# Macaron layer in fp32: moving the splits of the down-projection weights and of the latent weights between steps, and dropping GpSimd's waits

**Profile.** One profiled execution on the slowest core, in us unless ns is written; L12 is line 12 of the kernel. 1 busy time (PEld: TensorE's weight loads), 2 busy tenths in 40 slices (PEclk: granted clock), 3 DMA queues, 4 the chain that ended last, 5 costly groups with the idle time before them and its releaser, 6 DMA issues.

```text
span 2267.3 us, 39607 instructions
## 1 busy us (share of the span) xinstructions
PE 2231.6 (98%) x12188; PEld 1898.2 (84%) x12188; DVE 1561.1 (69%) x3539; ACT 933.1 (41%) x2313; POOL 576.6 (25%) x642
## 2 busy tenths in 40 slices
PE   8989999999999999999999999999999999999998
PEld 7978888888888888887788988888888888888887
DVE  7656666676666666667787666666666666666677
ACT  6543333443343333343365533333333333333334
POOL 5322222112221222212154332222222222222212
PEclk9999999999999999999999999999999999999999
DMA  4023333332333333333422223333332333333221
GB/s 159 17 76 109 112 112 107 108 97 77 83 94 112 108 112 112 103 117 97 158 82 94 62 58 83 82 82 82 82 81 80 81 82 82 82 82 82 79 71 75
DMA packets 217434, 207.11 MB, mean 91 GB/s; under 512 B 144288, under 2 KB 172832, under 8 KB 215328
## 3 DMA queue, kind: packets, MB, share of 16 engines
q1 hardware_dynamic: 196928, 162.32, 25.5%
q10 hardware_dynamic: 20448, 44.04, 5.7%
HBM read 101.45 MB, written 54.53 MB: 69 GB/s over the span
## 4 chain that ended last, share of the span: by engine, by line
PE 88%; DVE 5%; issue 2%; DMA 2%; ACT 1%; POOL 1%; SPq 1%; ACTq 0%; DVEq 0%; POOLq 0%
PE ps L756 71%; PE ps L1108 6%; PE ps L835 5%; PE ps L1064 2%; PE ps L770 1%; PE ps L782 1%; DVE stage L1976 1%; DVE arena L1641 1%; PE ps L1071 1%; ACT arena L1270 1%; DVE negmax L1966 1%; DVE stats L1650 0%; PE ps L784 0%; DMA arena<-arena 0%; DVE xacc L1988 0%
## 5 line engine op out<-in xcount | busy, mean ns | idle before, releaser
L756 PE MATMUL ps<-arena 128*128 128x512 f32 x3264 | 876.8, 404 | 8.1 <-DVE xacc L1743 4.9
L1641 DVE TENSOR_TENSOR arena<-ps,arena 128x512 fp32r<-128x512 f32 (+2 forms) x920 | 536.1, 598 | 452.4 <-ACT arena L1270 451.9
L1270 ACT ACTIVATE arena<-ps 128x512 fp32r<-128x512 f32 (+2 forms) x920 | 468.7, 526 | 786.3 <-PE ps L756 430.0
L756 PEld LDWEIGHTS ps<-arena 128*128 128x128 f32 x3264 | 578.0, 188 | 118.8 <-issue 9.8
L756 PE MATMUL ps<-zT,arena 128*128 128x512 f32 (+1 forms) x1746 | 438.2, 394 | 1.4 <-DVE ropeT L1641 0.8
L1988 DVE TENSOR_TENSOR xacc<-ps,xacc 128x512 f32<-128x512 f32 x512 | 350.8, 685 | 74.8 <-PE ps L756 65.8
L1534 ACT ACTIVATE stage<-ps,negmax 128x128 f32<-128x128 f32 (+6 forms) x512 | 259.2, 507 | 345.0 <-DVE negmax L1966 341.3
L756 PEld LDWEIGHTS ps<-zT,arena 128*128 128x128 f32 x1746 | 320.9, 188 | 74.1 <-issue 2.1
L2222 POOL TENSOR_TENSOR stage<-stage,pos_tab 128x512 f32<-128x512 f32 (+1 forms) x66 | 83.1, 1259 | 986.2 <-ACT stage L1270 965.1
L756 PE MATMUL ps<-keyT,arena 128*128 128x128 f32 (+6 forms) x1536 | 326.1, 321 | 3.4 <-ACT stage L1534 2.6
L756 PEld LDWEIGHTS ps<-keyT,arena 128*128 128x128 f32 x1536 | 256.4, 189 | 52.9 <-issue 17.3
(11 more groups left out here) (95 smaller groups left out, 1602.0 us busy)
## 6 DMA issues: line engine op xcount, KB each, us to landing
kept_out<-arena SPq DMA_DIRECT2D x16, 2048.0 KB, 6.4
arena<-arena SPq DMA_DIRECT2D x248, 128.0 KB, 3.0
arena<-kept_out ACTq DMA_DIRECT2D x30, 1024.0 KB, 5.7
stage<-in_wo SPq DMA_DIRECT2D x16, 1024.0 KB, 5.9
stage<-stage SPq DMA_DIRECT2D x248, 64.0 KB, 2.0
kept_q<-arena SPq DMA_DIRECT2D x16, 768.0 KB, 7.6
arena<-kept_q ACTq DMA_DIRECT2D x32, 384.0 KB, 3.5
out<-xacc SPq DMA_DIRECT2D x15, 512.0 KB, 2.7
```

Source lines behind the costliest of these rows:

```text
L756: last = nc.tensor.matmul(dst, w, m, start=start and n == 0, stop=stop and n == len(passes) - 1, skip_group_check=skip)
L1270: return nc.scalar.activation(dst, src, ACT.Copy)
L1641: return nc.vector.tensor_tensor(dst, src, part.bitcast(F32), ALU.subtract)
```

**Timings so far.**

- time, median of 3 runs: 2270.67 us (2269.1 to 2271.4)
- profiled execution: 2269.1 us, span 2267.3 us
- TensorE matmul busy: 2231.6 us (98% of the span)
- VectorE busy: 1561.1 us (69%)
- ScalarE busy: 933.1 us (41%)
- GpSimd busy: 576.6 us (25%)
- TensorE busy in 30 to 50 us (stage 0): 15.51 of 20 us
- TensorE busy in 1160 to 1185 us (stage 1): 23.71 of 25 us
- TensorE busy in 2230 to 2242 us (stage 2): 10.38 of 12 us
- chain of waits that ended last: PE 88%, DVE 5%, issue 2%, DMA 2%, ACT 1%, POOL 1%

**Task.**

```python
def _L0_ffn_ref(x, router_w, router_b, A, Bm):
    logits = flat @ router_w.T + router_b
    probs = jax.nn.softmax(logits, axis=-1)
    topv, topi = jax.lax.top_k(probs, TOP_K)
    gates = topv / jnp.sum(topv, axis=-1, keepdims=True)
    w = jnp.zeros((N, E)).at[jnp.arange(N)[:, None], topi].add(gates)
    h = jnp.einsum('nd,erd->ner', flat, A)
    hw = h * w[:, :, None]
    return jnp.einsum('ner,eor->no', hw, Bm) * SCALING

x = L0_attn_x
x = x + 0.5 * _L0_ffn_ref(_layernorm(x), router_w, router_b, A, Bm)
x = x + _L0_attn_ref(_layernorm(x), wq_a, q_norm_w, wq_b, wkv_a, kv_norm_w, wkv_b, wo)
x = x + 0.5 * _L0_ffn_ref(_layernorm(x), router_w, router_b, A, Bm)
```

**Modification.** Six things are moved. (1) The high part of `w_bm` on ScalarE goes from step 4 to step 3 of each stage. (2) Its low part on GpSimd goes from step 5, where it waited for `hw_ready`, to step 3 of stage 0 and to the end of the drained part of stages 1 and 2, behind the addition for h of tile 4; it waits for `hw_ready` no longer. (3) TensorE waits for `w_bm` at the end of step 5 instead of ahead of its first down product. (4) The chunks of `w_lat` are spread over other steps, and GpSimd's wait for `hw_ready` ahead of them goes. (5) In the first body of the attention VectorE splits q2 ahead of two turned tiles of probabilities. (6) There too, GpSimd splits `w_pe` within the rotation.

```diff
--- before.py
+++ after.py
@@ -339,8 +339,8 @@
 
             if not LAT[s]:
                 return []
-            at = [{1: (0,), 2: (1,), 3: (2,), 5: (3,), 6: (4, 5), 7: (6, 7)},
-                  {6: (0,), 8: (1,), 9: (2,), 10: (3,), 12: (4,), 13: (5,), 14: (6,), 15: (7,)}][s]
+            at = [{1: (0,), 2: (1,), 4: (2,), 5: (3,), 6: (4,), 7: (5, 6, 7)},
+                  {5: (0,), 6: (1,), 7: (2,), 9: (3,), 10: (4,), 11: (5,), 13: (6,), 14: (7,)}][s]
             return [s * KD + k for k in at.get(i, ())]
 
         def mom_at(s, i):
@@ -797,9 +797,6 @@
                 last.then_inc(hwt_done, 1)
 
             def ffn_down(f):
-                if f in F0:
-                    pe.wait_ge(bm_hi, F0.index(f) + 1)
-                    pe.wait_ge(bm_lo, F0.index(f) + 1)
                 if f % HT == 0:
                     pe.wait_ge(hwt_hi, f // HT + 1)
                     pe.wait_ge(hwt_lo, f // HT + 1)
@@ -874,6 +871,8 @@
                         pe.wait_ge(y_added, all_y(s - 1))
                     turn_h(f // HT - 1)
                 if i == 5:
+                    pe.wait_ge(bm_hi, s + 1)
+                    pe.wait_ge(bm_lo, s + 1)
                     return
                 if s == 0:
                     if i == 6:
@@ -1381,7 +1380,7 @@
                     gates(c)
                 if LAT[s] and i == NF[s] - 1:
                     turned_lat(s, 0)
-                if i == 4:
+                if i == 3:
                     split_bm(s)
                 if s and i + 3 < NF[s]:
                     norm_ffn(s, i + 3)
@@ -1886,9 +1885,10 @@
                 maxi(1, 3)
                 o_split(slot_n(p, 0, 0), 0)
                 norms(p, 0, 1)
+                fills("q2")
                 turn(1, 0)
                 turn(1, 1)
-                fills("q2", "m1")
+                fills("m1")
                 turn(1, 2)
                 turn(1, 3)
                 fills("q3", "m3")
@@ -2161,10 +2161,6 @@
                 if s == 1 and i == NF[1] - 1:
 
                     ln_lat(s, 0)
-                if i == 5:
-
-                    pool.wait_ge(hw_ready, F0[s] // HT + 1)
-                    split_bm(s)
                 add_h(F0[s] + i)
                 for n in mom_at(s, i):
                     ln_ffn(s, n)
@@ -2173,12 +2169,11 @@
                 if s == 1 and i == NF[1] - 1:
                     for j in range(1, 3):
                         ln_lat(s, j)
+                if i == 3:
+                    split_bm(s)
                 if s == 0 and i == NF[0] - 1:
                     ln_lat(0, 1)
                 for n in lat_at(s, i):
-                    if i % HT == 0:
-
-                        pool.wait_ge(hw_ready, (F0[s] + i) // HT)
                     if s == 0 and n == KD - 1:
                         ln_lat(0, 2)
                     lat_weights(n)
@@ -2232,8 +2227,8 @@
             def body(p, g, first=False, last=False):
                 ev = q_events(p, last, first)
                 if first:
-                    rotate(turns(p, 0, 1) + 1, qbase(p, 0) + ev["pf1"][0] + 1, c0=PART)
-                    split_wpe(p, 1)
+                    rotate(turns(p, 0, 1) + 1, qbase(p, 0) + ev["pf1"][0] + 1, c0=PART,
+                           between=lambda: split_wpe(p, 1))
                 else:
                     rotate(turns(p, g, 1), qbase(p, g) + ev["pe1"][0] + 1)
                 if not last and not first:
@@ -2265,6 +2260,8 @@
                     ln_ffn(s, i)
                     if i >= 3:
                         add_h(F0[s] + i - 3)
+                    if i == NT - 1:
+                        split_bm(s)
                 if s == 1:
                     ln_ffn(s, NT)
 
```

**After the run.** The kernel now needs 0.64% more time.

The changed kernel took 2286.15 us (median of 4 runs, 2282.5 to 2287.45) against 2271.03 us for the kernel before in the same comparison: a ratio of 1.0064, with a 95% interval of 1.0052 to 1.0077, so about 14.5 us slower. Over all 21 runs of the changed kernel on record, 2282.4 to 2288.9 us, the median is 2285.0 us. The profiled execution took 2287.03 us, with a span of 2285.2 us, 17.9 us longer than before.

What follows compares the result with a forecast made beforehand. It took VectorE's gate chain, for which TensorE waits in each FFN stage, as the bound; delays of 2 + 2 + 1 us less 1 to 2 us of gains gave about 3.3 us, so 2274.0 us, range 2269.0 to 2278.5.

Steps and rivals of the forecast that it cites:

- The mechanism at its start: FFN stages: GpSimd's earlier w_bm split runs through VectorE's gates and holds an operation, 2.1 us in stage 2.
- the terms 2 + 2 + 1 for the late gates: Gate delays reaching TensorE: 2 us in stage 2, another 2 us in stage 1, about 1 us in stage 0.
- the second comparison: VectorE's gate chain, stage 2: this operation, due at 2237.16, would wait for GpSimd until 2239.2, 2.1 us.
- every VectorE operation that works in SBUF alone: Gate chain: such operations wait for GpSimd's to end, taken from one comparison of 1.44 us against 0.41 us.
- The step that failed: FFN stages: TensorE's loss was counted as the gate delays, 2, 2 and 1 us, with no term for slower matmuls.
- The other moves: Rest of the change, beyond the moves of w_bm's split and copy: counted as nothing.
- The gains that the prediction subtracted: ScalarE's earlier w_bm copy, less GpSimd work in late steps and delay hidden in other waits: 1 to 2 us in all.
- ScalarE's copy in idle time: ScalarE's copy of w_bm moves into idle time: a gain of about half a microsecond in each of stages 1 and 2.
- lighter late steps: GpSimd has less to do in late steps: a small gain, given no size of its own.

**Why the prediction was right in direction and wrong in size.**

The prediction said 2274.0 us, 3.3 us slower, within 2269.0 to 2278.5 us. Measured were 2286.15 us, 14.5 us slower by the ratio (1.0064). The main cause: GpSimd's split of the down-projection weights, moved into VectorE's gates, made TensorE's idle stretches there longer, and behind each of them its granted clock fell to half. Together this is 13.3 of the 17.9 us between the two profiled executions.

**The mechanism at its start was right.** It said that GpSimd's split of the down-projection weights, no longer held back until the weighted h is ready, would run through VectorE's gate chain and make an operation there wait until it is over, 2 us in each of stages 1 and 2 and 1 us in stage 0. The trace shows a predicated copy of 2.51 us in place of 0.46 us, ending 0.3 us behind GpSimd's operation, and TensorE's turn of the weighted h came later by 2.1 us in stage 1 and 1.9 us in stage 2. In stage 0 it was 1.4 us, where a chunk of the latent weights also held a second operation of the chain (0.80 us in place of 0.19 us). So the terms 2 + 2 + 1 for the late gates were nearly right; they measured 5.4 us. Two details were not: the prediction held the second comparison, and in stages 1 and 2 it was the operation behind it; and it took every VectorE operation that works in SBUF alone to wait, while a reduction with one input, under a split of GpSimd, took its usual 0.42 us. The kernel before already had the pattern in it: one comparison of 1.44 us beside others of 0.41 us. The page "SBUF — State Buffer" of the Trainium skill, in "Who interferes with whom", states that "a DVE instruction with two SBUF inputs contends with a GpSimd instruction that reads SBUF" and calls the ports that the two share "an exclusive lock"; the trace agrees, with 2.50 us for a comparison of two SBUF inputs that started while GpSimd's 2.55 us split ran.

**The step that failed is what idle time of TensorE costs.** The prediction charged each stage with the delay alone; its sum has no term for matmuls that run slower behind it. But TensorE had to stand idle for 2.4 to 2.9 us in place of 0.6 to 1.5 us, and behind each of these three gaps its granted clock was at half, 1.2 GHz, for 6.8 us, so that the work that followed ran slow: six down products took 2.57 us and not 1.59 us. With each matmul of one trace set beside the same matmul of the other, that adds 2.8, 2.7 and 2.4 us in the three stages, 7.9 us, more than the delays of 5.4 us that it follows. An experiment shows it: with ten matmuls without use, 2.4 us in all, put into each gap, the gates were just as late, the clock stayed full, and the stretch behind each gap added 0.2 us. The kernel took 2278.55 us, 7.6 us less by the medians and 8.6 us less by the spans (by the ratios to the kernel before, 1.0064 and 1.0044, it is 4.5 us, with wide intervals). In the kernel before, an idle stretch of 1.5 us at the same place had left the clock at 1.00. The cost is not a fixed one: in the traces of two variants with the same late gates the half clock lasted 3.4 us behind three of the six gaps, and the slow matmuls cost 1.7 to 1.8 us there. The page "TensorE: Matmul & The Clock Gate" of the Trainium skill, in "Part 1: The HAM clock gate", lists two states of the clock, 1.2 GHz when idle and 2.4 GHz when busy; the trace agrees, with 0.50 and 1.00 in the rows.

**The main cause is that one move.** With the split of the down-projection weights alone put back behind the gates, the changed kernel took 2271.85 us (ratio to before 1.0010), 14.3 us less; with that move alone made to the kernel before, it took 2284.49 us (ratio 1.0059). In the trace of that last kernel the three stages lost 12.8 us, and 3.5 us more went in a part of the attention that was left as it was.

**The other moves were counted as nothing, and what one of them costs is open.** The split of the query weights for the rotation was put between the rotation's first and second operation. GpSimd works in order, so the rotation waited with it, 8.13 us, for ScalarE's copy, and TensorE waited twice, 1.8 and 1.5 us, for the turned queries of the second pair's attention. That is 3.0 us of this trace. With this split alone put back, the kernel took 2283.2 us, 3.0 us less by the medians and 2.1 us less in this part of the trace, and both waits went. But with the split of the down-projection weights back in place the same step gained nothing: 2271.85 us without it and 2272.52 us with it (ratios 1.0010 and 1.0009). And this part of the attention varies by itself: against the kernel before it lost 1.6 to 4.4 us in four traces with the split within the rotation, and 0.0, 0.9 and 3.5 us in three with the split behind it. So the waits are shown, their cost in the median is not. The diff shows the wait without a trace: what is put into an engine's stream brings its own wait with it.

**The gains that the prediction subtracted did not come.** It took 1 to 2 us off for ScalarE's copy in idle time and lighter late steps. With both splits back where they were, the rest of the change gave 2272.52 us against 2270.85 us (ratio 1.0009, 0.9999 to 1.0018): no gain, and perhaps a loss of a microsecond, for which the trace shows one place, a chunk of the latent weights that now meets the gates of tiles 4 to 7 of stage 1 and holds a comparison for 1.3 to 1.46 us in place of 0.41 us. Whether that costs anything at the end was not settled by the times. ScalarE's copy, which the prediction counted as half a microsecond won in each of stages 1 and 2, now stands ahead of ScalarE's copy of h: TensorE waits for that 0.5 us in step 4, where it was idle for 0.2 us, and the paired matmuls show 0.3 us lost in each of the two stages there, with about 0.15 us won back at the turn of the weighted h in the kernel with both splits put back.

The sum as these pairs of matmuls give it: late gates 5.4, slow matmuls 7.9, the attention of pair 1 3.0, step 8 to 13 of stage 1 0.8, and 0.8 in small steps elsewhere, of 17.9 us between these two executions; the medians are 15.1 us apart.

**What to carry to other kernels.**

Before work of GpSimd is moved, look what VectorE does at the new place: an operation of VectorE with two operands in SBUF that starts under a long one of GpSimd took as long here as that one had left, and a wait that seems to hold GpSimd up for nothing may be there to keep the two apart. Where a delay makes TensorE's idle stretch longer, ask for the granted clock behind it, since the slow matmuls can cost more than the wait; a few matmuls without use, no longer than the gap, tell the two shares apart. Size such a filler from a row of the trace: 20 of them here took 4.63 us and became the delay themselves.

**What the runs showed of the hardware.**

- Idle stretches of TensorE of 2.4, 2.7 and 2.9 us, in stretches in which it was busy 2.97 of 6.5 us (stage 0), 3.59 of 6.7 us and 3.60 of 6.2 us, were each followed by a granted clock of 0.50; stretches of 0.6 and 1.5 us at the same places were not. The half clock lasted 6.8 us in six of the nine such cases of three kernels and 3.4 us in the others. With 2.4 us of small matmuls in them, and 0.2 to 0.7 us idle left, the clock stayed at 1.00.
- What GpSimd holds is not VectorE as a whole. Under GpSimd's split of 33.46 to 35.04 us a reduction with one input took its usual 0.42 us, while the next operation, with two inputs in SBUF, took 0.80 us in place of 0.19 us. VectorE's operations of 128x1024 with one operand in PSUM took 1.21 to 1.23 us under GpSimd's splits as beside them (in the kernel before, 1.22 us at 1166.50 us, under the split of 1166.67 to 1169.05 us).
- GpSimd is held a little as well: its split of the down-projection weights took 2.55 to 2.57 us in the gates and 2.39 us apart from them, and its addition for h 0.65 us in place of 0.48 us.
